# Expert projection: routing with one threshold per token, and four of eight groups weighed on ScalarE

**Profile.** The page is one execution under the profiler, slowest core; times in us unless marked ns, Lnnn a source line. Parts: engine busy times, 40 slices in busy tenths (PEclk is TensorE's granted clock), DMA queues, the critical chain, the costliest instruction groups (busy, mean ns, idle before and its releaser), DMA issues.

```text
span 1356.8 us, 18935 instructions
## 1 busy us (share of the span) xinstructions
PE 1063.0 (78%) x5250; PEld 802.7 (59%) x5250; DVE 866.6 (64%) x2538; ACT 476.2 (35%) x985; POOL 393.8 (29%) x436
## 2 busy tenths in 40 slices
PE   2458665478698899589878986759989778988895
PEld 1235433346587889356556664448889745566565
DVE  4878766778788698354355336869788745335522
ACT  2224281134244344323333323424444433322330
POOL 3515633116556465000000006636556400000000
PEclk9758975659899899699989997969999889988998
DMA  5000000000000000000000000000000000000002
GB/s 191 0 0 0 1 0 0 0 0 1 0 1 1 1 1 1 0 0 1 1 0 1 0 1 1 0 0 1 1 1 1 1 1 1 1 0 0 1 1 62
DMA packets 6336, 9.49 MB, mean 7 GB/s; under 512 B 624, under 2 KB 4720, under 8 KB 6000
## 3 DMA queue, kind: packets, MB, share of 16 engines
q1 hardware_dynamic: 6256, 8.58, 1.9%
HBM read 6.48 MB, written 2.10 MB: 6 GB/s over the span
## 4 chain that ended last, share of the span: by engine, by line
issue 26%; PE 24%; DVE 5%; POOL 2%; ACT 2%; DVEq 0%; POOLq 0%; ACTq 0%
PE PS L716 6%; PE PS L814 5%; PE PS L848 4%; PE PS L778 2%; DVE acc L1600 1%; PE PS L840 1%; PE PS L802 1%; PE PS L803 1%; PE PS L698 1%; POOL X L490 1%; POOL xn L487 1%; POOL xn L484 1%; PE PS L823 1%; PE PS L832 0%; PE PS L764 0%
## 5 line engine op out<-in xcount | busy, mean ns | idle before, releaser
L716 PE MATMUL PS<-wqkv_h,xt_h 128*128 128x384 f32 x512 | 187.2, 366 | 22.4 <-DVE acc L1596 11.0
L1101 ACT ACTIVATE prod<-PS,gate_s 128x192 f32<-128x192 f32 x384 | 140.8, 419 | 176.5 <-PE PS L716 174.1
L1600 DVE SCALAR_TENSOR_TENSOR acc<-PS,gate_s,acc 128x192 f32<-128x192 f32 x512 | 183.1, 405 | 8.4 <-PE PS L716 7.9
L716 PE MATMUL PS<-wqkv_l,xt_h 128*128 128x384 f32 x512 | 176.6, 345 | 0.0
L716 PE MATMUL PS<-wqkv_h,xt_l 128*128 128x384 f32 x512 | 176.6, 345 | 0.0
L1143 ACT ACTIVATE p_t<-PS 128x512 f32<-128x512 f32 (+3 forms) x160 | 83.8, 533 | 192.7 <-PE PS L805 100.5
L814 PE MATMUL PS<-p_t,qkv 128*65 128x512 f32 (+3 forms) x320 | 149.6, 552 | 0.0
L848 PEld LDWEIGHTS PS<-late,mx_s 128*128 128x128 f32 x1024 | 134.4, 196 | 15.8 <-issue 9.6
L1648 DVE TENSOR_REDUCE row_max<-PS 128x1 f32<-128x512 f32 (+3 forms) x160 | 93.6, 606 | 74.8 <-PE PS L781 37.0
L1678 DVE TENSOR_TENSOR mx_s<-PS,att_t 128x512 f32<-128x512 f32 x128 | 87.0, 687 | 83.9 <-PE PS L840 83.5
L848 PE MATMUL PS<-late,mx_s 128*128 128x128 f32 x1024 | 137.0, 280 | 0.0
(11 more groups left out here) (264 smaller groups left out, 2044.8 us busy)
## 6 DMA issues: line engine op xcount, KB each, us to landing
out_dram<-X SPq DMA_DIRECT2D x1, 2048.0 KB, 8.7
raw<-wqkv_dram SPq DMA_DIRECT2D x1, 1536.0 KB, 6.5
late<-late_dram SPq DMA_DIRECT2D x1, 1088.0 KB, 8.7
raw<-split_dram SPq DMA_DIRECT2D x1, 896.0 KB, 8.8
early<-early_dram SPq DMA_DIRECT2D x1, 745.5 KB, 4.4
w_gx<-w_in_dram SPq DMA_DIRECT2D x8, 1.0 KB, 4.0
w_ga<-w_a_dram SPq DMA_DIRECT2D x8, 1.0 KB, 2.3
X<-x_dram SPq DMA_DIRECT2D x2, 0.5 KB, 9.9
```

The costliest lines, as they stand in the source:

```text
L716: last = nc.tensor.matmul(bank(4 + g % RING)[:, 0:2 * QKV], x_part[:, par, tok], w_part[:, cols], start=(m == 0), stop=(m == 2))
L1101: nc.scalar.activation(prod[:, t % 2, 2 * m + h, :], bank(4 + g % RING)[:, h * QKV:(h + 1) * QKV], ACT.Copy, scale=gate_s[:, par, t, e:e + ...
L1600: last = v.scalar_tensor_tensor(acc[:, q, h, :], y, weight, acc[:, q, h, :], ALU.mult, ALU.add)
```

**Starting point.**

| | before |
|---|---|
| median of 3 runs | 1361.95 us (1360.3 to 1363.26) |
| the profiled execution, its time | 1358.65 us |
| its span, granted clock | 1356.8 us, 0.872 |
| busy: TensorE, VectorE, ScalarE, GpSimd | 1063.0, 866.6, 476.2, 393.8 us |
| projection of the first experts stage | from 369.5 us to 542.6 us in the span |
| projection of the second experts stage | ends at about 1074 us |

**Reference program.**

```python
logits = normalize(x) @ normalize(sim) - sigmoid(gates)          # 16 experts
gated  = relu(logits)
mask   = gated > 0
inactive = sum(mask, axis=1) == 0
mask   = where(inactive & (expert in top_k(logits, 2)), 1, mask) # fallback: the two largest, ties by index
rw     = softmax(where(mask > 0, gated, -inf))
q = einsum('bte,bted->btd', rw, einsum('btc,ecd->bted', x, q_proj))   # k and v alike
...
x = x + 0.5 * experts(layernorm(x))
```

**Change tried.** ScalarE weighs groups 0, 2, 4 and 6, VectorE groups 1, 3, 5 and 7. GpSimd has one more addition of 384 columns per tile. The routing is rewritten: instead of a chain of masks over (strictly greater than the second largest, or equal and among the first so many, if the token has no positive logit; or positive), it takes one threshold per token, zero where the largest logit is positive and the second largest logit otherwise, and keeps what is at or over it, but of those equal to it only a counted number. Twelve steps stand in place of fifteen, spread over the 12 group slots of three tiles in place of 15; the last step now holds the reciprocal, the scaling that releases the weights, and the copy.

```diff
@@ -32,7 +32,7 @@
 QKV = 3 * HD
 
 
-ACT_GROUPS = (0, 2, 5)
+ACT_GROUPS = (0, 2, 4, 6)
 DVE_GROUPS = tuple(g for g in range(E // 2) if g not in ACT_GROUPS)
 ACC = 2 * len(DVE_GROUPS)
 PROD = 2 * len(ACT_GROUPS)
@@ -449,8 +449,9 @@
                     n, q = CT * c + t, t % 2
 
                     pool.wait_ge(sem("prod_done", s), PROD * CT * c + (PROD * (N0 + t) + 2 * PROD))
-                    own.did(nc.gpsimd.tensor_tensor(prod[:, q, 2:4, :], prod[:, q, 2:4, :], prod[:, q, 4:6, :], ALU.add))
-                    own.settle()
+                    for part in (4, 6):
+                        own.did(nc.gpsimd.tensor_tensor(prod[:, q, 2:4, :], prod[:, q, 2:4, :], prod[:, q, part:part + 2, :], ALU.add))
+                        own.settle()
                     pool.wait_ge(sem("acc_done", s), ACC * CT * c + (ACC * (N0 + t) + 2 * ACC))
                     own.did(nc.gpsimd.tensor_tensor(prod[:, q, 2:4, :], prod[:, q, 2:4, :], acc[:, q, :, :], ALU.add))
                     own.settle()
@@ -463,7 +464,7 @@
                         if ahead and t == 1:
                             normalised(s, c + 2, par)
 
-                with own.loop(0, CHUNKS // 2 - 1, 4 * CT) as i:
+                with own.loop(0, CHUNKS // 2 - 1, 6 * CT) as i:
                     for par in range(2):
                         chunk(2 * i + par, par, True)
                 for par in range(2):
@@ -1532,49 +1533,44 @@
                     elif step == 1:
                         dve.wait_ge(sem("lg_copied", s), after(C0 + c))
                         own.did(v.tensor_tensor(gl[:, :, :], gl[:, :, :], sgate[:, :].unsqueeze(1).broadcast_to([P, CT, E]), ALU.subtract))
-                    elif step == 2:
+                    elif step in (2, 3):
                         carry_wait(dve)
-                        for t in range(CT):
+                        for t in range(2 * step - 4, 2 * step - 2):
                             own.did(v.max(m8[:, par, t, :], gl[:, t, :]))
-                    elif step == 3:
+                    elif step == 4:
 
                         own.did(v.tensor_scalar(gc[:, 0, :], t1, 0.0, None, ALU.max))
-                        own.did(v.tensor_scalar(g1[:, :, :], gl[:, :, :], 0.0, None, ALU.max))
-
                         own.did(v.tensor_tensor(gc[:, 1, :], t1, t2, ALU.is_equal))
                         own.did(v.tensor_scalar(gc[:, 2, :], t1, 0.0, None, ALU.is_le))
-                        own.did(v.tensor_tensor(g3[:, :, :], gl[:, :, :], over_e(t2), ALU.is_equal))
-                    elif step == 4:
-                        v.tensor_tensor(ge[:, par], g1[:, :, :], over_e(gc[:, 0, :]), ALU.subtract).then_inc(sem("gd_ready", s), 1)
-                        own.did(v.tensor_scalar(gc[:, 1, :], gc[:, 1, :], 1.0, None, ALU.add))
-                        own.did(v.tensor_tensor(g2[:, :, :], gl[:, :, :], over_e(t2), ALU.is_gt))
+                    elif step == 5:
+
+                        v.scalar_tensor_tensor(ge[:, par], gl[:, :, :], 0.0, over_e(gc[:, 0, :]), ALU.max, ALU.subtract).then_inc(sem("gd_ready", s), 1)
+                        own.did(v.tensor_tensor(gc[:, 3, :], t2, gc[:, 2, :], ALU.mult))
+                        own.did(v.scalar_tensor_tensor(gc[:, 1, :], gc[:, 1, :], 1.0, gc[:, 2, :], ALU.add, ALU.mult))
+                    elif step == 6:
+
+                        own.did(v.tensor_tensor(g3[:, :, :], gl[:, :, :], over_e(gc[:, 3, :]), ALU.is_equal))
+                        own.did(v.tensor_tensor(g2[:, :, :], gl[:, :, :], over_e(gc[:, 3, :]), ALU.is_ge))
+                    elif step == 7:
                         own.did(v.tensor_tensor_scan(g4[:, :, :].rearrange(flat), seg[:, some], g3[:, :, :].rearrange(flat), 0.0, ALU.mult, ALU.add))
-                    elif step == 5:
-                        own.did(v.tensor_tensor(g4[:, :, :], g4[:, :, :], over_e(gc[:, 1, :]), ALU.is_le))
-                    elif step == 6:
+                    elif step == 8:
                         own.did(v.tensor_tensor(g3[:, :, :], g3[:, :, :], g4[:, :, :], ALU.mult))
-                    elif step == 7:
-                        own.did(v.tensor_tensor(g3[:, :, :], g3[:, :, :], g2[:, :, :], ALU.add))
-                    elif step == 8:
-                        own.did(v.tensor_tensor(g3[:, :, :], g3[:, :, :], over_e(gc[:, 2, :]), ALU.mult))
                     elif step == 9:
 
-                        own.did(v.scalar_tensor_tensor(g3[:, :, :], gl[:, :, :], 0.0, g3[:, :, :], ALU.is_gt, ALU.add))
+                        then(v.tensor_tensor(g3[:, :, :], g3[:, :, :], over_e(gc[:, 1, :]), ALU.is_le))
+                        own.did(v.tensor_tensor(g3[:, :, :], g3[:, :, :], g2[:, :, :], ALU.mult))
                     elif step == 10:
                         dve.wait_ge(sem("ge_done", s), after(C0 + c))
-                        own.did(v.tensor_tensor(g3[:, :, :], g3[:, :, :], ge[:, par], ALU.mult))
+                        then(v.tensor_tensor(g3[:, :, :], g3[:, :, :], ge[:, par], ALU.mult))
+                        own.did(v.reduce_sum(gc[:, 3, :], g3[:, :, :], AX.X))
                     elif step == 11:
-                        own.did(v.reduce_sum(gc[:, 3, :], g3[:, :, :], AX.X))
-                    elif step == 12:
-                        own.did(v.reciprocal(gc[:, 3, :], gc[:, 3, :]))
-                    elif step == 13:
+                        then(v.reciprocal(gc[:, 3, :], gc[:, 3, :]))
                         v.tensor_tensor(gate_s[:, par], g3[:, :, :], over_e(gc[:, 3, :]), ALU.mult).then_inc(sem("rw_done", s), 1)
-                    elif step == 14:
                         dve.wait_ge(sem("rw_done", s), after(C0 + c))
                         own.did(v.tensor_copy(gate[:, bass.ds(CT * c, CT), :], gate_s[:, par]))
 
-                ROUTE_STEPS = 15
-                ROUTE = 1 + CT + 5 + 3 + 5 + 3 + 1
+                ROUTE_STEPS = 12
+                ROUTE = 1 + CT + 3 + 2 + 2 + 1 + 1 + 2 + 2 + 2
 
                 def combine(c, par, t, between=None):
 
```

**Outcome.** About level: a run takes 0.5% more time than it did.

| | before | after |
|---|---|---|
| median | 1360.74 us (1356.03 to 1363.26, 8 runs) | 1367.86 us (1363.81 to 1370.18, 8 runs) |
| ratio, 95% interval | | 1.005, 1.003 to 1.007: slower, by half a per cent |
| the profiled execution: time, span, granted clock | 1358.65 us, 1356.8 us, 0.872 | 1364.39 us, 1362.3 us, 0.879 |
| VectorE's loop over pairs of chunks, instructions | 304 | 254 |

The account below looks back on a forecast made before the run. The prediction took TensorE as nearly the bound in the projections, waiting for VectorE. Gains of 8 us over the chunks and 1 in the first routings, less 4 at the ends, made about 5 us faster: 1357 us, 1348 to 1367.

Parts of the forecast that it names:

- TensorE is nearly the bound, and VectorE is what it waits for: In both projections: a chunk takes TensorE about 20 us, 19 needed; it idled only 1.5 us in 40, until VectorE freed banks.
- VectorE is relieved of 3 us per chunk and a few small steps: In the projections: one group per tile leaves VectorE, 8 accumulations of about 0.37 us per chunk, with a few small routing steps.
- The two buffers of products absorb GpSimd's longer work: In the projections: buffers absorb most of GpSimd's 18.8 us per chunk, leaving 0.5 to 0.6 us gained per chunk, about 8 us.
- the rival outcome that the prediction named: GpSimd sets the pace: 0.3 us lost per chunk and 4 at the ends, about 1370 us; chance of slower 0.26.
- The late release delays ScalarE: At chunk boundaries, within the slower case: weights released only after a chunk's last group delay ScalarE; no separate size given.
- The end of each projection, where the attention waits for the last gather: Two additions behind ScalarE's last group lengthen the 2.77 us wait by about 2 us each, 4 us in all.
- The first, unhidden routing 0.5 us shorter per stage: At the start of each stage: the routing that nothing hides gets some 0.5 us shorter, 1 us gained in the sum.

**Why the prediction was wrong.**

The main cause of the measured outcome is that VectorE's routing instructions were held until GpSimd instructions underway ended, on the path that releases the next chunk's weights. A chunk (four tiles) became 1.9 us longer, net of what VectorE's lighter share gives back, 22.6 us over twelve chunks. The end of the waits at the turn of VectorE's loop, where it jumps back for the next pair of chunks, was worth about 20 us and hid nearly all of it. Shown: with GpSimd's additions cut to 8 of 192 columns and nothing else edited, a chunk fell from 21.93 to about 19.6 us and the kernel from 1367.9 to 1328.1 us (one run).

- **TensorE is nearly the bound, and VectorE is what it waits for: right**, and the bound was about where the prediction put it (19 us per chunk; 19.6 reached with GpSimd's additions short). But VectorE was not idle "almost never". The same 40 us have a second row of accumulations, the first of each tile, with 3.1 us of waiting, mostly for TensorE: `L1596 DVE SCALAR_TENSOR_TENSOR acc<-PS,gate_s,prod 128x192 f32<-128x192 f32 x16 | 5.8, 406 | 3.1 <-PE PS L716 2.9`.
- **VectorE is relieved of 3 us per chunk and a few small steps: the step that failed.** The eight accumulations went, but the routing, reckoned as slightly cheaper, rose from 6.15 to 8.81 us per chunk with two instructions fewer. The prediction priced each routing instruction by itself and GpSimd's additions as GpSimd's own affair. The row to stop at was in the trace before: instructions on 64 columns that took 0.60 to 0.63 us beside others of the same kind at 0.21. The place of a hold matters more than the sum: with the routing of before and the new division of the groups, routing took 7.9 us per chunk, the instruction that releases the weights 0.32, and the kernel 1352.8 us.
- **The two buffers of products absorb GpSimd's longer work: right as far as it went.** Inside the projections no engine waited for a gather in the changed kernel. GpSimd cost through VectorE, not through late rows. In the rival outcome that the prediction named, about 1370 us because late gathers hold the buffers and the late release delays ScalarE, the second half fits; the first half did not happen. That its time is near the measured one is luck: it reckoned with 0.3 us lost per chunk, where 1.9 were lost, and without the gain at the turns.
- **The late release delays ScalarE: seen as a rival, and sized too small.** ScalarE waited 2.4 us for the weights at each boundary between chunks. The place alone costs little: with the old routing and its last three steps put equally late a chunk took 21.02 us against 20.67. Place and hold together cost 1.27 us in the change (21.93 against 20.66 with the steps moved two groups forward, 1349.3 us), where the releasing instruction itself was held, 0.98 us against 0.22, and steps ahead of it too.
- **The turn of the loop was left out of the sum.** The prediction took it as unchanged. The change shortens VectorE's loop body from 304 to 254 instructions, and the waits at its turns (four, of 2.7 to 4.1 us), with TensorE at half clock behind some, went. With the body lengthened to 308 by idle increments the waits came back and the kernel took 1391.7 us. The Trainium skill's page "Runtime: NRT & Kernel Launch" says under "Instruction fetch mechanics" that a taken branch to code outside a window of two blocks of 256 instructions has to fetch it by DMA first. The trace agrees in kind: instruction transfers were 49 packets before, 29 after and 50 with the lengthened body. It doesn't settle the length at which it begins: a body of 302 instructions waited in one projection and not in the other.
- **The end of each projection, where the attention waits for the last gather: right.** Forecast 4 us lost in all, measured 3.8. **The first, unhidden routing 0.5 us shorter per stage: not seen**, 9.53 us against 9.55 from one `xt_l` to the next.

Each half of the change by itself shows how they hang together. The division of the groups alone was a gain, 1352.8 us. The routing alone, with the old groups, cost 24 us (1385.4). Together they make 1367.9. Away from the turns a chunk is 0.6 us longer with the groups alone, about 2.5 with the routing alone and 1.9 with both, so the two losses do not add up. That the lighter VectorE takes up part of the holding would fit, but no run shows it. The routing alone also keeps the waits at the turns of the second projection, which the change has not.

**What to carry to other kernels.**

Before work is moved to GpSimd, look which VectorE instructions run beside it on data in SBUF alone. Here a held `tensor_tensor`, scan or copy took what was left of the GpSimd instruction underway and about 0.1 us more, in place of its own 0.2 to 0.3, and one on the path that releases another engine passed it on. Compare the ends of such instructions with GpSimd's ends in the timeline; equal ends give the hold away, and a few short instructions of the same shape give the true price. And count a loop body's instructions when a wait called "issue" stands at its turn: removing instructions can be worth more than their time.

**What the runs showed of the hardware that was not expected.**

- VectorE's `tensor_tensor` on 64 columns took 0.21 us free and up to 1.07 us beside GpSimd; on four columns 0.15 and 1.03. A copy took 0.19 and 0.89, a scan 0.28 and up to 1.10. Reductions (0.22), reciprocals (0.17) and the accumulations from PSUM (0.73 a pair) kept their time beside GpSimd. The Trainium skill's page "SBUF — State Buffer" says under "Who interferes with whom" that a Vector instruction with two SBUF inputs, or a copy in a two-port mode, contends with GpSimd for an exclusive port pair (with two inputs, only where the GpSimd instruction reads SBUF), so that the second to issue waits out the first, and that reductions never contend on this chip. The trace agrees, L1561 ending 0.08 us behind GpSimd's addition.
- The hold depends on phase, and phase repeats: the same instructions were held in every chunk of a kernel (8.81 and 8.83 us of routing in two chunks, one of each projection), and a shift of the steps by two groups chose others.
